# Layer 1 of a sandwich block in two pairs of tiles, with the first pair's routing weights applied on VectorE

**Trace summary.** One profiled execution on the slowest core, in us unless ns is written; L12 is line 12 of the kernel. 1 busy time (PEld: TensorE's weight loads), 2 busy tenths in 40 slices (PEclk: granted clock), 3 DMA queues, 4 the chain that ended last, 5 costly groups with the idle time before them and its releaser, 6 DMA issues.

```text
span 242.5 us, 3754 instructions; the slowest of 8 cores (240.3 to 242.5 us)
## 1 busy us (share of the span) xinstructions
PE 221.7 (91%) x1305; PEld 185.2 (76%) x1305; DVE 162.6 (67%) x396; ACT 110.1 (45%) x231; POOL 83.7 (35%) x76
## 2 busy tenths in 40 slices
PE   5999896999999999987799988989989988999995
PEld 1698796989999999865687657866757757778895
DVE  2347975857877856477889487668998776346352
ACT  3267643645544242127375951332379952232220
POOL 8276976477343533230022023131020113043220
PEclk9999999999999999999999999999999999999999
DMA  6999990000000000000010000000000000000001
GB/s 151 289 323 329 330 321 11 4 0 0 0 3 0 0 3 1 0 4 0 0 43 4 0 17 30 0 0 0 3 0 1 0 3 1 0 0 3 0 0 43
DMA packets 5618, 11.64 MB, mean 48 GB/s; under 512 B 736, under 2 KB 2400, under 8 KB 5600
## 3 DMA queue, kind: packets, MB, share of 16 engines
q1 hardware_dynamic: 5168, 11.14, 14.7%
q10 hardware_dynamic: 432, 0.26, 0.4%
HBM read 11.14 MB, written 0.26 MB: 47 GB/s over the span
## 4 chain that ended last, share of the span: by engine, by line
PE 66%; DVE 11%; ACT 9%; issue 5%; POOL 5%; DMA 1%; DVEq 1%; ACTq 0%
PE g_ps L441 3%; PE g_ps L453 3%; PE u_ps L441 3%; PE u_ps L443 3%; PE u_ps L442 3%; PE g_ps L455 3%; PE g_ps L454 3%; PE g_ps L443 3%; PE acc L524 3%; PE g_ps L442 3%; PE acc L471 3%; PE acc L473 3%; PE acc L472 3%; PE acc L526 2%; PE acc L525 2%
## 5 line engine op out<-in xcount | busy, mean ns | idle before, releaser
L1022 POOL TENSOR_TENSOR hid<-hid,R 128x512 f32<-128x512 f32 x18 | 24.4, 1354 | 100.0 <-DVE hid L824 85.3
L1014 POOL TENSOR_TENSOR hid<-hid,spread 128x384 f32<-128x384 f32 x20 | 25.0, 1251 | 27.6 <-DVE hid L806 27.6
L680 ACT ACTIVATE hid<-g_ps 128x384 f32<-128x384 f32 x24 | 11.8, 491 | 27.7 <-PE g_ps L455 25.0
L792 DVE TENSOR_TENSOR prob_lo<-prob,prob_hi 128x512 fp32r<-128x512 f32 x24 | 18.9, 801 | 7.4 <-ACT prob L776 7.1
L662 ACT ACTIVATE h_hi<-t_ps 128x512 fp32r<-128x512 f32 (+1 forms) x25 | 14.2, 566 | 18.5 <-PE t_ps L434 14.2
L524 PE MATMUL acc<-w_hi,h_hi 128*128 128x256 f32 x72 | 20.6, 286 | 0.9 <-DVE h_lo L792 0.9
L696 ACT ACTIVATE hid<-g_ps 128x512 f32<-128x512 f32 x18 | 10.8, 600 | 22.3 <-PE g_ps L443 16.4
L806 DVE SCALAR_TENSOR_TENSOR hid<-hid,g_ps 128x384 f32<-128x384 f32 x24 | 13.2, 550 | 11.1 <-ACT hid L680 10.9
L471 PE MATMUL acc<-w_hi,h_hi 128*128 128x256 f32 x72 | 20.6, 286 | 0.0
L792 DVE TENSOR_TENSOR h_lo<-t_ps,h_hi 128x512 fp32r<-128x512 f32 (+1 forms) x25 | 16.2, 649 | 6.4 <-ACT h_hi L662 6.3
L525 PE MATMUL acc<-w_lo,h_hi 128*128 128x256 f32 x72 | 20.1, 279 | 0.0
(11 more groups left out here) (208 smaller groups left out, 634.1 us busy)
## 6 DMA issues: line engine op xcount, KB each, us to landing
w_in<-in_w SPq DMA_DIRECT2D x23, 384.0 KB, 11.7
X<-in_x SPq DMA_DIRECT2D x3, 128.0 KB, 4.6
w_in<-in_w SPq DMA_DIRECT2D x3, 128.0 KB, 4.5
qkv_in<-in_qkv SPq DMA_DIRECT2D x1, 384.0 KB, 15.6
qkv_in<-in_proj SPq DMA_DIRECT2D x1, 256.0 KB, 3.0
mask<-in_mask SPq DMA_DIRECT2D x1, 256.0 KB, 2.6
...
```

The source lines that it names most:

```text
L792: return v.tensor_tensor(dst, src, hi.bitcast(F32), ALU.subtract)
L1014: tt(h, h, spread, ALU.mult).then_inc(weighted, 1)
L1022: tt(h, h, R[:, t:t + 1, :].broadcast_to([P, IC, E]), ALU.mult).then_inc(weighted, 1)
```

**Old kernel.**

| | us |
|---|---|
| median of 3 runs | 245.39 |
| profiled execution, its own time | 244.33 |
| its span (slowest core; the others from 240.3) | 242.5 |
| busy in the span: TensorE, VectorE | 221.7, 162.6 |
| busy in the span: ScalarE, GpSimd | 110.1, 83.7 |

**Reference program.**

```python
x = x + 0.5 * ffn(layernorm(x))      # layer 1: mixture of experts, all 512 tokens of a sequence
x = x + attn(layernorm(x))           # causal, 16 heads, 4 key heads, head size 16
x = x + 0.5 * ffn(layernorm(x))      # layer 2, same weights

def ffn(x):                          # E=32 experts, top 8, H=256, I=96
    probs = softmax(x @ gate_w.T)
    routing = top-8 of probs, divided by their sum, zero elsewhere
    g = einsum('th,eih->eti', x, Wg); u = einsum('th,eih->eti', x, Wu)
    expert_out = einsum('eti,ehi->eth', silu(g) * u, Wd)
    return einsum('te,eth->th', routing, expert_out)
```

**Modification.** Layer 1 has two pairs, (C0, O0) and (O1, C1), of 256 tokens each. A block m is two chunks of one pair; blocks 0 to 11 are the first pair's, 12 to 23 the second's. Both chunks of a block lie side by side in one bank of 512 columns. The units of C1 are gone, 12 units (layer 2) stay. The two tiles of a pair share one accumulator bank; there are two up slots and two slots of h_hi and h_lo, and three banks of their own for everything else. The first pair's routing weights are multiplied into the product in PSUM on VectorE ("weigh it"); the second pair's on GpSimd ("gate it"). Of the weights' remainders (lo) of chunks 1 to 23, 17 are on GpSimd (before 9) and 6 on VectorE (before 14). The tiles O1 and C1 are loaded after chunk 5. The projection's weights have buffers of their own and are loaded with the rest. All four lists of steps are new.

```diff
-FRONT = (C0, O0, O1)
-FT = len(FRONT) * P
-UNITS = [(1, C1, j) for j in range(NJ)] + [(2, t, j) for t in OWN_TILES for j in range(NJ)]
+PAIRS = ((C0, O0), (O1, C1))
+FN = len(PAIRS[0])
+FT = FN * P
+PER = 2
+NB_P = CH // PER
+UNITS = [(2, t, j) for t in OWN_TILES for j in range(NJ)]
-U_SLOTS = 3
-H_SLOTS = 3
+U_SLOTS = 2
+H_SLOTS = 2
...
 PE_ORDER (the new one, cut)
+    ("G", 0), ("part up",), ("U", 0), ("warm", 16), ("G", 1), ("warm", 17), ("spread", 0), ("U", 1), ("G", 2), ("U", 2), ("D", 0), ("G", 3), ("D", 1),
+    ("U", 3), ("G", 4), ("D", 2), ("U", 4), ("G", 5), ("D", 3), ("U", 5), ("G", 6), ("turn", "1", 2), ("U", 6), ("G", 7), ("turn", "1", 3), ("D", 4),
...
+    ("D", 8), ("U", 11), ("D", 9), ("G", 12), ("D", 10), ("D", 11), ("U", 12), ("G", 13), ("U", 13), ("turn", "a", 0), ("G", 14), ("turn", "a", 1),
+    ("qkv", 0), ("G", 15), ("qkv", 1), ("U", 14), ("kt", 0), ("D", 12), ("U", 15), ("kt", 1), ("qt", 1, 0, 0), ("G", 16), ("s", 1, 0), ("s", 1, 1),
...
+    ("U", 20), ("turn", "y", 1), ("U", 21), ("proj", 1), ("G", 22), ("D", 19), ("D", 20), ("G", 23), ("U", 22), ("turn", "2", 1), ("U", 23),
+    ("begin gate", 0), ("logit", "2", 1), ("D", 21), ("gate", 0), ("D", 22), ("D", 23), ("begin gate", 1), ("begin up", 0), ("gate", 1), ("up", 0),
...
 DVE_ORDER (the new one, cut)
+    ("stats", "1", 0), ("stats", "1", 1), ("norm", "1", 0), ("turn", "1", 0), ("norm", "1", 1), ("turn", "1", 1), ("tops", 0), ("split lo", 1),
+    ("route", 0), ("split lo", 2), ("gate it", 0), ("up it", 0), ("split lo", 4), ("gate it", 1), ("weigh it", 0), ("up it", 1), ("split lo", 6),
+    ("lo it", 0), ("gate it", 2), ("weigh it", 1), ("up it", 2), ("lo it", 1), ("weigh it", 2), ("stats", "1", 2), ("gate it", 3), ("split lo", 9),
...
 POOL_ORDER (the new one, cut)
+    ("stats", "1", 0), ("first lo", 0), ("stats", "1", 1), ("first lo", 1), ("pool lo", 3), ("pool lo", 5), ("first lo", 2), ("pool lo", 7),
+    ("pool lo", 10), ("pool lo", 8), ("pool lo", 13), ("stats", "1", 2), ("pool lo", 11), ("pool lo", 14), ("pool lo", 16), ("stats", "1", 3),
...
-ACC = {C0: 2, O0: 1, O1: 0, C1: 0}
+ACC = {t: n for n, tiles in enumerate(PAIRS) for t in tiles}
...
-        acc = [ps(f"acc{b}") for b in range(3)]
-        bank = [ps(f"bank{b}") for b in range(BANKS - 1)] + [acc[ACC[C0]]]
-        u_slots = (u_ps, t_ps, bank[0])
+        acc = [ps(f"acc{b}") for b in range(len(PAIRS))]
+        bank = [ps(f"bank{b}") for b in range(BANKS)]
+        u_slots = (u_ps, t_ps)
...
+                elif name in ("G", "U"):
                     m, = at
+                    part, dst, full = (0, g_ps, g_full) if name == "G" else (1, u_slots[m % U_SLOTS], u_full)
+                    if name == "G":
+                        pe.wait_ge(gated, m)
                     else:
+                        wait(pe, h_lo_done, m - U_SLOTS + 1)
...
+                    for n, k in enumerate(chunks_of(m)):
+                        if k == 0 and m == 0:
+                            continue
+                        if k and m < NB_P:
+                            pe.wait_ge(*is_split(k))
+                        last = chunk(dst[:, n * FT:(n + 1) * FT], k, part, tokens)
+                    last.then_inc(full, 1)
...
                 elif name == "up it":
...
-                    if m < EARLY:
+                    if m < NB_P:
                         v.drain()
                     else:
-                        dve.wait_ge(weighted, m + 1)
-                    v.tensor_tensor(glu_of(m), u, hid[:, m % 2, 0:FT], ALU.mult).then_inc(glu_done, 1)
+                        dve.wait_ge(weighted, m + 1 - NB_P)
+                    v.tensor_tensor(u, u, hid[:, m % 2, :], ALU.mult).then_inc(mid_done if m < NB_P else glu_done, 1)
+                elif name == "weigh it":
+                    m, = at
+                    u = heads_of(u_slots[m % U_SLOTS][:], PER)
+                    if m == 0:
+                        dve.wait_ge(*is_taken(("spread", 0)))
+                    v.drain()
+                    v.tensor_tensor(u, u, spread[0].unsqueeze(1).broadcast_to([P, PER, FT]), ALU.mult).then_inc(glu_done, 1)
...
                 elif name == "gate it":
...
-                    if m < EARLY:
-                        pool.wait_ge(glu_done, m + 1)
-                        h = unweighted[m]
-                    else:
-                        pool.wait_ge(gated, m + 1)
-                        h = hid[:, m % 2, 0:FT]
-                    tt(h, h, spread, ALU.mult).then_inc(weighted, 1)
+                    pool.wait_ge(gated, m + 1)
+                    h = heads_of(hid[:, m % 2, :], PER)
+                    tt(h, h, spread[1].unsqueeze(1).broadcast_to([P, PER, FT]), ALU.mult).then_inc(weighted, 1)
```

More of the change, by code:

```diff
@@ L68 @@
 FIRST_OF = {(layer, t): n for n, (layer, t, j) in reversed(list(enumerate(UNITS)))}
-HURRIED = (LAST_OF[1, C1], N_UNITS - 1)
-U_SLOTS = 3
-H_SLOTS = 3
+U_SLOTS = 2
+H_SLOTS = 2
 PE_ORDER = [
[L76 to L79, removed]
[6 rows of a table removed]
-    ("begin up", 1), ("turn", "a", 0), ("gate", 1), ("up", 1), ("turn", "a", 1), ("qkv", 0), ("qkv", 1), ("kt", 0), ("hidden", 0), ("begin gate", 2),
[6 rows of a table removed]
[L93 to L96, removed]
[9 rows of a table removed]
[L106 to L112, removed]
@@ new lines @@
+    ("warm", 0), ("warm", 1), ("warm", 2), ("warm", 3), ("warm", 4), ("warm", 5), ("warm", 6), ("warm", 7), ("warm", 8), ("warm", 9), ("warm", 10),
+    ("turn", "1", 0), ("warm", 11), ("turn", "1", 1), ("part", 0), ("warm", 12), ("logits", 0), ("warm", 13), ("part", 1), ("warm", 14), ("warm", 15),
[11 rows of a table added]
+    ("begin gate", 0), ("logit", "2", 1), ("D", 21), ("gate", 0), ("D", 22), ("D", 23), ("begin gate", 1), ("begin up", 0), ("gate", 1), ("up", 0),
[8 rows of a table added]
+    ("st", 2, 3, 2), ("av", 2, 2, 3), ("av", 2, 3, 0), ("hidden", 3), ("st", 2, 3, 3), ("begin gate", 5), ("gate", 5), ("back", 2, 0),
@@ new lines @@
+    ("av", 2, 3, 1), ("av", 2, 3, 2), ("av", 2, 3, 3), ("up", 4), ("back", 2, 1), ("down", 2), ("turn", "y", 2), ("hidden", 4), ("proj", 2),
+    ("begin up", 5), ("begin down", 3), ("up", 5), ("down", 3), ("turn", "2", 2), ("begin gate", 6), ("logit", "2", 2), ("gate", 6),
+    ("begin down", 4), ("hidden", 5), ("down", 4), ("begin gate", 7), ("gate", 7), ("begin up", 6), ("begin down", 5), ("up", 6), ("begin gate", 8),
+    ("gate", 8), ("hidden", 6), ("begin up", 7), ("down", 5), ("up", 7), ("begin gate", 9), ("gate", 9), ("hidden", 7), ("begin down", 6),
@@ L113 @@
+    ("begin up", 8), ("up", 8), ("begin gate", 10), ("down", 6), ("begin up", 9), ("up", 9), ("hidden", 8), ("gate", 10), ("begin up", 10),
+    ("begin down", 7), ("down", 7), ("hidden", 9), ("up", 10), ("begin down", 8), ("begin gate", 11), ("gate", 11), ("hidden", 10), ("down", 8),
+    ("begin up", 11), ("up", 11), ("begin down", 9), ("down", 9), ("hidden", 11), ("begin down", 10), ("down", 10), ("begin down", 11), ("down", 11),
 ]
 ACT_ORDER = [
-    ("first hi", 0), ("turn", "1", 0), ("turn", "1", 1), ("whole", "1", 0), ("turn", "1", 2), ("first hi", 1), ("whole", "1", 2), ("whole", "1", 1),
@@ L117 @@
-    ("split hi", 1), ("tanh", 0), ("split hi", 2), ("first hi", 2), ("tops",), ("tanh", 1), ("split hi", 3), ("split hi", 4), ("tanh", 2),
[8 rows of a table removed]
-    ("qkv", 0), ("ksplit", 0), ("qkv", 1), ("kt", 0), ("hidden", 0), ("ksplit", 1), ("qsplit", 1, 0), ("qsplit", 1, 1), ("qt", 1, 0, 0), ("kt", 1),
-    ("gate", 2), ("hidden", 1), ("qt", 1, 1, 0), ("turn", "a", 2), ("qt", 1, 0, 1), ("qkv", 2), ("e", 1, 0, 0), ("qsplit", 2, 0), ("ksplit", 2),
-    ("e", 1, 0, 1), ("gate", 3), ("e", 1, 1, 0), ("hidden", 2), ("kt", 2), ("e", 1, 1, 1), ("qt", 1, 1, 1), ("hidden", 3), ("e", 1, 2, 0),
@@ L129 @@
-    ("gather", 1, 0), ("e", 1, 2, 1), ("e", 1, 3, 0), ("gate", 4), ("e", 1, 3, 1), ("qsplit", 2, 1), ("split hi", 25), ("gather", 1, 1),
-    ("hidden", 4), ("gate", 5), ("turn", "y", 1), ("turn", "2", 1), ("whole", "2", 1), ("hidden", 5), ("gate", 6), ("top", "2", 1), ("qt", 2, 1, 0),
-    ("gate", 7), ("turn", "a", 3), ("qkv", 3), ("ksplit", 3), ("hidden", 6), ("qt", 2, 0, 0), ("kt", 3), ("gate", 8), ("gate", 9), ("hidden", 7),
[3 rows of a table removed]
-    ("turn", "2", 2), ("whole", "2", 2), ("gate", 12), ("hidden", 11), ("top", "2", 2), ("gate", 13), ("hidden", 12), ("gate", 14), ("hidden", 13),
@@ L136 @@
-    ("gate", 15), ("hidden", 14), ("gate", 16), ("hidden", 15), ("gate", 17), ("hidden", 16), ("hidden", 17),
+    ("first hi", 0), ("turn", "1", 0), ("turn", "1", 1), ("whole", "1", 0), ("whole", "1", 1), ("first hi", 1), ("split hi", 1), ("tops", 0),
+    ("split hi", 2), ("first hi", 2), ("split hi", 3), ("tanh", 0), ("split hi", 4), ("split hi", 5), ("tanh", 1), ("spread", 0), ("split hi", 6),
[6 rows of a table added]
+    ("ksplit", 0), ("hi it", 13), ("qkv", 1), ("tanh", 15), ("split hi", 25), ("kt", 0), ("qsplit", 1, 0), ("qsplit", 1, 1), ("ksplit", 1),
[4 rows of a table added]
@@ new lines @@
```

(185 more changed lines are left out.)

20 lines of the change are left out of this document (6 added, 14 removed), and 115 rows, old and new, of tables (ACT_ORDER, DVE_ORDER, PE_ORDER, POOL_ORDER).

**After the run.** The kernel now needs 3.1% less time.

| | before | after |
|---|---|---|
| median, us | 245.26 (4 runs) | 237.47 (4 runs, 236.78 to 238.22) |
| span of the slowest core, us | 242.5 | 235.9 (others from 232.9) |
| busy: TensorE, VectorE | 221.7, 162.6 | 217.3, 165.0 |
| busy: ScalarE, GpSimd | 110.1, 83.7 | 109.2, 76.5 |

The ratio is 0.9693 with a 95% interval of 0.9649 to 0.9738: 3.1% faster.

A forecast was written before the change was run, and what follows sets the result against it. TensorE was taken to bound the kernel where the change acts. Transpositions -2.9, start -1, first attention -3 and new waits +1 sum to -5.9, from 245.4 to 239.5 us, range 234.5 to 245.5.

The forecast's parts named there:

- TensorE bounds, and narrower matmuls cost nothing: Layer 1 in two pairs: same columns, 0.12 us per 256-column matmul, 4.3 us a block, 24 blocks 102 us; no added time.
- 24 transpositions removed: Fourth tile's six units: 24 of 72 transpositions feeding t_ps go, 0.12 us each, all on the path: -2.9 us.
- First attention: Transition into and rest of the first attention: ten second-pair blocks fill it, where 2.8 us were idle in 105 to 120: -3 us.
- Start: Kernel's beginning: two tiles instead of three to normalise and route, against a longer VectorE chain before the first down block: -1 us.
- VectorE takes the weighing of the first pair without bounding it: First pair's blocks: VectorE needs 2.8 us of weighing and remainders plus about 3.4 of splits per 4.3 us block, claimed not to bound.
- +1 us for new waits: VectorE gets 12 weighings of 0.69 us, 8 us, against 8 remainders handed to GpSimd: 1 us added.
- The strongest way to slower: First pair: VectorE delays freeing one of two up slots, 12 blocks some 1 us each: 251 us; slower overall given 0.14.

**Why the forecast time held, and which terms of it did not.**

The forecast was 239.5 us (234.5 to 245.5); measured were 237.47 us against 245.26 us, a ratio of 0.9693 (0.9649 to 0.9738). The main cause is the first attention: with ten blocks of layer 1 around it instead of six units, TensorE's idle time there fell from 6.2 us to 0.7 us, and the time lost in 102 to 165 us (the time less 0.118 us for each matmul of 256 columns in it, or of 128, and more for wider ones in proportion; it goes to idling, to waits between matmuls or to a low clock) from 12.7 to 6.1 us. Against it stands a start that lost 4.0 us more; the work removed gave 2 to 3 us.

**TensorE bounds, and narrower matmuls cost nothing.** Held behind the start. 384 columns came 0.17 us apart and 256 columns 0.12 us apart, and layer 1 in pairs has the same columns. In 30 to 78 us, the first pair, TensorE was busy for 46.0 of 48.0 us with 384 matmuls.

**24 transpositions removed, forecast 2.9 us, all on the path.** Right in kind, some 25% too large: with each of the remaining twelve groups of four done twice, 48 more, the kernel took 241.85 us, 4.4 us more, so 24 are worth 2.2 us. The forecast took 0.12 us for each from rows of 256-column matmuls of another kind; transpositions of a group start 0.11 us apart in the trace, and each of the 48 cost 0.09 us of the kernel's time. They stand in layer 2, so the price at the place of the removed ones is carried over and not measured.

**First attention, forecast -3 us.** Right in kind, less than half the size: 6.6 us less lost in that stretch and 1.0 us behind it. The forecast started from the 2.8 us of idle time of one 15 us stretch and left next to nothing for the rest of the attention. Two kernels bear the cause out. With all of layer 1 ahead of the attention, nothing left out, the time was 268.71 us, 31 us more; with half of the second pair ahead of it, 251.18 us, 13 us more. The second is not a clean size: its step list was the tuned one stretched, and it lost 16.3 us in 102 to 165 where the kernel before, with as much filler, lost 12.7. Of its 10 us over the new kernel there, 6.6 are what the comparison before to after shows for the filler together with its list; how much the amount of filler alone is worth was not isolated.

**Start, forecast -1 us.** This step failed. At 30 us 11.1 us of work were done, against 15.0 us before, and at 102 us the new kernel was still 4.0 us behind. The sum looked at what is waited for (two tiles instead of three) and let that outweigh VectorE's longer chain ahead of the first down block, of which it named routing, three splits and two weighings (the list has one weighing there). The third of these splits is the remainder of chunk 6, ahead of the hidden remainder of block 0: VectorE took 2.24 us for it while GpSimd made another chunk's remainder at the same time, and up block 2 waited 2.5 us, since with two up slots it needs the one of block 0. During that wait the granted clock fell, and TensorE ran its next 13 matmuls at half clock. Two experiments look at either half. Warming matmuls in the waits kept the granted clock at 1.00 in the first 30 us (0.79 and 0.87 without) and the kernel took 235.41 us, 2 us less, with VectorE's chain as slow as before. The remainder of chunk 6 one step later gave 234.31 us, 3 us less, and was level with the kernel before at 30 us; this takes away the wait together with the half clock behind it, so the two gains overlap and do not add up. A third up slot, which would have spared up block 2 that wait, was not tried. The page TensorE: Matmul & The Clock Gate of the Trainium skill, section "HAM oscillation", describes such an alternation of waits and matmuls at the lower clock; the trace agrees, 0.21 us between matmuls behind the wait and 0.12 us once the clock had risen again.

**VectorE takes the weighing of the first pair without bounding it, +1 us for new waits.** Held from 30 us on, where the loss against the kernel before grew no further (3.9 us at 30 us, 4.0 us at 102 us); not in the first blocks, as told above. The weighing was not the source of the gain either. With the weights of the last eight of the twelve blocks back on GpSimd, and five remainders back on VectorE, the time was 239.13 us, ratio 0.9742 (0.9707 to 0.9778), overlapping that of the new kernel; the first four blocks were not moved. The strongest way to slower, each of the twelve blocks delayed by about 1 us through the two up slots, happened at one block only: one wait of 2.5 us for the hidden remainder in the whole span.

The near match of 239.5 and 237.5 us thus rests in part on luck, on two misses that cancel: 4.6 us too little for the attention and what follows it, 5.0 us too little loss at the start (forecast -1, measured +4.0). These are sums over the spans, which fell by 6.6 us. The executions that the spans are of took 244.33 and 237.67 us, 6.7 us apart; the medians fell by 7.8 us, because the profiled execution of the kernel before was a little faster than its median.
